# Delta layer of a decoder: the block inversion moved ahead of the state copy, eight wider loads for its result, the norm weight folded into Wo

### What does this kernel compute?

```python
h = silu(causal_conv(x, conv_w))
q, k = l2norm(h @ Wq), l2norm(h @ Wk); v = h @ Wv; g = h @ Wg
beta = sigmoid(h @ Wb)
for each chunk:                       # S is the state of the head
    kb = k * beta
    A = tril(kb @ k.T, -1)
    U = solve_triangular(eye + A, v * beta - kb @ S, lower=True)
    o = q @ S + tril(q @ k.T) @ U
    S = S + k.T @ U
rms = o * rsqrt(mean(o * o) + eps)
x1 = layernorm(x + (rms * norm_w * silu(g)) @ Wo)
```

### What does the change do?

VectorE runs `invert_quads` before `update_halves`, and the rest of the inversion before `copy_state` and `rest_of_v`. X and Y lie in one tile and one scratch tensor; eight loads, each with the blocks of both, take the place of sixteen. Wo's rows are scaled by `norm_w` once, on ScalarE ahead of the loop, and the multiplication of the gate by `norm_w` on GpSimd is gone. The gated rows are transposed into the other one of two PSUM banks, so that `merge_y` of half c waits for `at_low` of half c alone, and ScalarE does `att_high` before the first tap product.

```diff
-        normw = sb("normw", [P, DV])
+        normw = sb("normw", [P, 1])
-        xd = sb("xd", [P, NC * H1, P])
-        yd = sb("yd", [P, NC * H1, P])
+        xyd = sb("xyd", [P, 2 * NC * H1, P])
+        xd, yd = (xyd[:, i * NC * H1:(i + 1) * NC * H1, :] for i in range(2))
-        x_back, y_back = (io[n].rearrange("(g d) r j -> d r g j", d=NB) for n in ("inv", "invt"))
+        back = io["inverses"].rearrange("(g d) r j -> d r g j", d=NB)
...
-                sp.dma_start(io["inv"].rearrange("b r j -> b (r j)"), inv[:, 0:SB * SB]).then_inc(inv_out, 16)
-                sp.dma_start(io["invt"], invt[:, :, :]).then_inc(inv_out, 16)
+                sp.dma_start(io["inverses"][0:BLOCKS].rearrange("b r j -> b (r j)"), inv[:, 0:SB * SB]).then_inc(inv_out, 16)
+                sp.dma_start(io["inverses"][BLOCKS:2 * BLOCKS], invt[:, :, :]).then_inc(inv_out, 16)
                 for d in range(NB):
-                    sp.dma_start(xd[d * SB:(d + 1) * SB, :, d * SB:(d + 1) * SB], x_back[d]).then_inc(inv_in, 16)
-                    sp.dma_start(yd[d * SB:(d + 1) * SB, :, d * SB:(d + 1) * SB], y_back[d]).then_inc(inv_in, 16)
+                    sp.dma_start(xyd[d * SB:(d + 1) * SB, :, d * SB:(d + 1) * SB], back[d]).then_inc(inv_in, 16)
...
             def merge_tm(b, c):
-                pe.wait_ge(inv_in, times(b, 32 * NB))
+                pe.wait_ge(inv_in, times(b, 16 * NB))
             def merge_y(b, c):
-                after(pe, at_los, b, back=1)
+                after(pe, at_los, b, c + 1, 1)
             def transpose_att(b, c):
-                bk = bank[7 - 2 * c]
-                after(pe, gated, b, 2 * c + 2)
+                bk = bank[5 + 2 * c]
+                after(pe, gated, b, 3 + c)
...
             def weight_high(i):        # ScalarE
                 act.wait_ge(w_in[i], 16)
+                if i == 4:
+                    act.wait_ge(small_in, 16 * 5)
+                    act.activation(stages[i], stages[i], ACT.Copy, scale=normw[:, :]).then_inc(w_o_scaled, 1)
+                    act.wait_ge(w_o_scaled, 1)
...
                 copy_merge(b, 0)       # step, ScalarE
                 copy_merge(b, 1)
-                products(0)
                 if behind:
                     att_high(pb, 0)
                     att_high(pb, 1)
+                products(0)
...
                 taps_of(4)             # step, VectorE
+                if ahead:
+                    invert_quads(nb)
                 update_halves(b, 0)
                 update_halves(b, 1)
                 taps_of(5)
+                if ahead:
+                    invert_eights(nb)
+                    invert_blocks(nb, 0)
                 if behind:
                     normed(pb, np_, 1)
                 if ahead:
-                    invert_quads(nb)
-                    invert_eights(nb)
+                    invert_blocks(nb, 1)
                 copy_state(b)
-                if ahead:
-                    invert_blocks(nb, 0)
                 rest_of_v(b, par)
-                if ahead:
-                    invert_blocks(nb, 1)
...
-            def gate_weights(b, par, c):   # GpSimd, with its calls
-                after(pool, sgs, b, c + 1)
-                pool.tensor_tensor(heads(sgw[:, par, c, :]), heads(sgw[:, par, c, :]), bcast(normw[:, :].unsqueeze(1), [P, H1, DV]),
-                                   ALU.mult).then_inc(sgws.sem, 1)
```

More of the change, by code:

```diff
@@ L197, in delta_layer @@
         mbs = sig("mbs", NC)
-        sgws = sig("sgws", NC)
         ls = sig("ls", NC)
@@ L221, in delta_layer @@
         w_his = sem("w_his")
+        w_o_scaled = sem("w_o_scaled")
         w_los = sem("w_los")
@@ L272, in _ @@
             sp.dma_start(consts[:, :], io["consts"]).then_inc(small_in, 16)
-            sp.dma_start(normw[:, :], io["norm_w"].partition_broadcast(P)).then_inc(small_in, 16)
+            sp.dma_start(normw[:, :], io["norm_w"].rearrange("(p o) -> p o", o=1)).then_inc(small_in, 16)
             def load_xt(b, par):
@@ L691, in att_high @@
                 after(act, wo_s, b, c + 1, 1)
-                act.activation(at_hi[c][:, :, :], bank[7 - 2 * c][:, :].rearrange("p (k n) -> p k n", k=KT), ACT.Copy)\
+                act.activation(at_hi[c][:, :, :], bank[5 + 2 * c][:, :].rearrange("p (k n) -> p k n", k=KT), ACT.Copy)\
                    .then_inc(at_his.sem, 1)
@@ L906, in gate @@
                 after(dve, osqs, b, c + 1)
-                after(dve, sgws, b, c + 1)
+                after(dve, sgs, b, c + 1)
                 after(dve, om_s, b, c + 1)
@@ L918, in att_low @@
                 after(dve, at_his, b, c + 1)
-                dve.tensor_tensor(at_lo[c][:, :, :], bank[7 - 2 * c][:, :].rearrange("p (k n) -> p k n", k=KT),
+                dve.tensor_tensor(at_lo[c][:, :, :], bank[5 + 2 * c][:, :].rearrange("p (k n) -> p k n", k=KT),
                                   at_hi[c][:, :, :].bitcast(F32), ALU.subtract).then_inc(at_los.sem, 1)
@@ L1030, in _ @@
         def _(pool):
-            for x in (h_los, rns, mbs, sgws, ls, ybs, rrs, rss):
+            for x in (h_los, rns, mbs, ls, ybs, rrs, rss):
                 x.open(pool)
@@ L1104, in _ @@
             for c in range(NC):
-                gate_weights(b0, 0, c)
-            for c in range(NC):
                 norm_scales(b1, 1, c)
@@ L1122, in step @@
                     h_low(b2, par)
-                if ahead:
-                    gate_weights(nb, np_, 0)
-                    gate_weights(nb, np_, 1)
                 if ahead > 1:
@@ L2091, in decoder @@
     io["x2"] = nc.dram_tensor("x2_scratch", (B, L, D), F32, kind="Internal").ap()
-    for name in ("diag", "inv", "invt"):
-        io[name] = nc.dram_tensor(name + "_scratch", (BLOCKS, SB, SB), F32, kind="Internal").ap()
+    for name, n in (("diag", BLOCKS), ("inverses", 2 * BLOCKS)):
+        io[name] = nc.dram_tensor(name + "_scratch", (n, SB, SB), F32, kind="Internal").ap()
     delta_layer(nc, io)
```

### What does the profiler show before the change?

One profiled execution on the slowest core, in us unless ns is written; L12 is line 12 of the kernel. 1 busy time (PEld: TensorE's weight loads), 2 busy tenths in 40 slices (PEclk: granted clock), 3 DMA queues, 4 the chain that ended last, 5 costly groups with the idle time before them and its releaser, 6 DMA issues. The chain is left out here.

```text
span 2065.2 us, 40289 instructions
## 1 busy us (share of the span) xinstructions
PE 1825.6 (88%) x14248; PEld 1533.0 (74%) x14248; DVE 1180.8 (57%) x2059; ACT 698.0 (34%) x1449; POOL 505.8 (24%) x584
## 2 busy tenths in 40 slices
PE   3888888888888888758999999999977999999998
PEld 3777777777777777646777777777756988988887
DVE  4566666666666665434777777777754233233233
ACT  5344434443434342123434344443423111111111
POOL 3344434343434444220212122121210000000000
PEclk8899999999999999868999999999988999999999
DMA  4011111111111111035344454544505110010010
GB/s 131 20 30 40 40 38 38 38 38 28 38 38 38 38 38 29 26 119 139 99 128 122 117 143 104 129 115 117 129 22 192 40 41 26 35 41 31 30 41 21
DMA packets 167849, 137.75 MB, mean 67 GB/s; under 512 B 67056, under 2 KB 137840, under 8 KB 167792
## 3 DMA queue, kind: packets, MB, share of 16 engines
q1 hardware_dynamic: 167792, 137.00, 24.1%
HBM read 57.77 MB, written 28.31 MB: 42 GB/s over the span
## 5 line engine op out<-in xcount | busy, mean ns | idle before, releaser
L92 PE MATMUL f_bank<-f_xt_hi,f_w 128*128 128x256 f32 x1024 | 292.4, 286 | 1.8 <-DVE f_xt_lo L2010 1.8
L94 PE MATMUL f_bank<-f_xt_hi,f_w 128*128 128x256 f32 x1024 | 290.4, 284 | 0.0
L93 PE MATMUL f_bank<-f_xt_lo,f_w 128*128 128x256 f32 x1024 | 288.7, 282 | 0.0
L2020 DVE TENSOR_SCALAR f_hq<-f_bank,f_b 128x256 fp8e4<-128x256 f32 x128 | 61.8, 484 | 253.2 <-ACT f_hq L1976 252.5
L92 PEld LDWEIGHTS f_bank<-f_xt_hi,f_w 128*128 128x128 f32 x1024 | 194.0, 189 | 3.9 <-issue 2.1
L1976 ACT ACTIVATE f_hq<-f_bank,f_b 128x256 fp8e4<-128x256 f32 x128 | 60.6, 474 | 402.7 <-PE f_bank L94 402.7
L93 PEld LDWEIGHTS f_bank<-f_xt_lo,f_w 128*128 128x128 f32 x1024 | 194.7, 190 | 0.4
L94 PEld LDWEIGHTS f_bank<-f_xt_hi,f_w 128*128 128x128 f32 x1024 | 192.6, 188 | 0.0
L1652 DVE TENSOR_REDUCE c_mx<-c_bank 128x2 f32<-128x512 f32 x256 | 165.0, 686 | 36.7 <-PE c_bank L1402 36.0
L1567 ACT ACTIVATE c_pt<-c_bank 128x512 f32<-128x512 f32 x256 | 132.2, 613 | 91.2 <-PE c_bank L1419 91.2
L395 PE MATMUL d_bank<-d_yd,d_ells 128*128 128x128 f32 x256 | 59.7, 427 | 98.4 <-DMA d_yd<-invt_scratch 98.4
(11 more groups left out here) (225 smaller groups left out, 4707.2 us busy)
## 6 DMA issues: line engine op xcount, KB each, us to landing
c_kst<-c_k_hi SPq DMA_DIRECT2D x128, 128.0 KB, 2.3
c_qst<-c_q_hi SPq DMA_DIRECT2D x128, 128.0 KB, 3.4
d_xt<-in_xt SPq DMA_DIRECT2D x16, 518.0 KB, 4.5
d_xn<-in_x SPq DMA_DIRECT2D x16, 512.0 KB, 3.6
x_scratch<-d_xn SPq DMA_DIRECT2D x16, 512.0 KB, 2.8
c_xr<-x_scratch SPq DMA_DIRECT2D x16, 512.0 KB, 4.3
c_kst<-c_k_lo SPq DMA_DIRECT2D x64, 128.0 KB, 2.3
c_qst<-c_q_lo SPq DMA_DIRECT2D x64, 128.0 KB, 3.2
```

Source lines behind the costliest of these rows:

```text
L92: pe.matmul(out, lhi, rhi, start=first, stop=False)
L93: pe.matmul(out, lhi, rlo, start=False, stop=False)
L94: return pe.matmul(out, llo, rhi, start=False, stop=last)
L2020: dve.tensor_scalar(hq[:, par, m, :], bank[j % 4][:, L:2 * L], b1[:, m:m + 1], 0.0, ALU.add, ALU.max, saturate=False)\
```

### How fast was the old version?

| | us |
|---|---|
| time before, median of 3 runs | 2067.82 (2066.57 to 2073.03) |
| profiled execution: its time, its span | 2067.31, 2065.2 |
| TensorE matmuls busy | 1825.6 (88%) |
| VectorE busy | 1180.8 (57%) |
| ScalarE busy | 698.0 (34%) |
| GpSimd busy | 505.8 (24%) |
| TensorE `merge_tm` (L395) idle before it, all 16 batches | 98.4, released by the load of `yd` |

### Faster or slower?

The edit saved 6.8% of the run time.

The changed kernel takes 1928.23 us (median of 4 runs, 1926.6 to 1930.82) against 2067.86 us for the kernel before (2066.57 to 2073.03). The ratio is 0.9322, with a 95% interval of 0.9302 to 0.9341: 139.6 us less. The profiled execution has a span of 1927.5 us.

The account below looks back on a forecast made before the run. TensorE's path was taken to set the end, until its own work becomes the limit. Per batch 5.5 + 1.9 + 0.5 - 1.5 = 6.4 us, about 15 batches, 96 us, less 2: 1974 us, range 1942 to 2010.

Parts of the forecast that it names:

- The wait for the blocks: TensorE's idle time ahead of merge_tm, for inverted blocks from HBM: would vanish, 5.5 us a batch.
- the second wait: TensorE's 1.6 us a batch ahead of merge_y for the low part of the gated rows: would shrink, 0.5 us entered.
- The scaling of Wo: Added work in the prologue, ahead of the loop: perhaps 2 us, once.
- The clock: Half clock at merge_tm's sixteen matmuls: part would go, 3.79 us becoming some 1.9 us, gain 1.9 us a batch.
- The state copy: On VectorE, sliding behind the inversion: TensorE would wait 1 to 2 us a batch, entered as a 1.5 us loss.
- The way in which I saw the time end slower: TensorE idles about 7 us a batch for the late state copy, half clock mid-work: about 2085 us; slower given 0.03.
- the multiplication on GpSimd: Multiplying the gate by norm_w, removed by the change: claimed not on the path, no gain entered.

### Why was the prediction right in direction and too small in size?

**What was predicted.** I forecast a gain of 94 us (1974 us, range 1942 to 2010). The kernel gained 139.6 us and took 1928.23 us, below the range.

**The main cause.** Before, TensorE waited twice near the start of every step of the delta layer: ahead of the matmuls of `merge_tm` for the inverted blocks, and then ahead of those of `merge_y` for the low part of the gated rows. The chain to that low part stood behind a tap product on ScalarE and, in some steps, behind the load of `xt` (the input of the convolution) at the end of the same DMA queue. Behind the first wait TensorE's clock was granted at half (0.50), in some steps behind the second too. The change ends both waits, and TensorE now runs nearly without a gap: 98.4 us of idle time ahead of `merge_tm` fell to 2.6, 24.4 us ahead of `merge_y` to 3.2, and the matmuls themselves, as many as before, take 1788.4 us instead of 1825.6. Against that, the state copy costs 11.8 us more (the wait for it rose from 1.0 to 12.8). These four differences give 95.8 + 21.2 + 37.2 - 11.8 = 142.4 us, of which 139.6 were measured.

**It takes several parts.** With the wider loads alone the kernel took 2017.33 us, a gain of 51.0 us. With `att_high` (the step on ScalarE that makes the high part of the gated rows) ahead of the first tap product as well it took 1984.76, a gain of 84.9. With the other bank for the transposed rows and the weight fold too, that is, the whole change but for VectorE's order, it took 1961.05, a gain of 107.2. The order brings the last 32.4 us; alone, on the kernel before, it gained 40.1. So no part is the one that did it; the loads, the largest of those run one by one, hold about a third, and what a part is worth depends on which waits the others have left. The bank, the fold and `att_high` were not run alone on the kernel before, and the share of the bank was never parted from the rest.

**The wait for the blocks: right, and larger in total.** I had taken 5.5 us a step for it and argued that eight issues in place of sixteen save some 4 us and the order 2 to 3 us. The issues took 3.75 us, the blocks now land about 2.9 us before TensorE needs them, and the wait went. Over all 16 batches it was 95.8 us, where 15 times 5.5 are 83; the first three waited about 7 us and the last 10.1. With VectorE's order alone this wait fell by 80.9 us, 5 us a step, but 21.9 of them came back as waiting for the state copy.

**The step that failed: the second wait.** I had put what the wait for the low part of the gated rows would give at 0.5 us a step, because "its chain loses a tap product". I took its length from the trace as it stood, about 1.6 us a step. But it lies behind the first one in the same step, and it grows when the first shrinks: with the wider loads alone it rose from 24.4 us to 41.0, and with VectorE's order alone to 51.9. And the tap product that I counted as a short piece of work waited for the load of `xt`: 3.2 us in all before, 14.5 with the wider loads alone, 20.7 with VectorE's order alone. Moving `att_high` ahead of that product took the load off the path. On top of the wider loads it was worth 33.9 us (84.9 - 51.0), more than four times the 7.5 us that I had entered for the whole of this wait.

**Where the missing 46 us lie.** The second wait is the largest part, but not the whole: for it I had entered 7.5 us and 21.2 went, 13.7 more. The wait for the blocks gave 13.3 more than entered, the clock 8.7 more (37.2 for 28.5), and the state copy cost 10.7 less (11.8 for 22.5). All four erred to the same side. The scaling of Wo, entered with 2 us once, took 2.00 us on ScalarE.

**The clock: right where I looked, missed elsewhere, and not a term of its own.** I had entered 1.9 us a step for the half clock, 28.5 us, at `merge_tm` alone. The matmuls there became 27.2 us shorter (59.7 to 32.5), as forecast; those of all other lines became 10.0 us shorter, which I had put at nothing. That idle time is what cost them shows in the kernel before with TensorE kept busy by 44 filler calls ahead of `merge_tm`, matmuls whose result is overwritten: its other matmuls took 1788.6 us, as in the changed kernel, with nothing else altered (the kernel itself took 2107.21 us, as the filling took 160.3). But it was wrong to add the clock as if it were paid at its place. When seven wider filler calls took up most of that wait in the kernel before, `merge_tm` took 2.05 us in place of 3.79 and the kernel was 0.9% slower (2086.86 us): `merge_y` could start no earlier, and the half clock came there. The 37.2 us were gained because both waits went, not because one group of matmuls got its clock back.

**The state copy: right, and cheaper than forecast.** I expected TensorE to wait 1 to 2 us a step for it. It waits 0.8 us (11.8 us more over 15 steps). With GpSimd's multiplication of the gate put back in the changed kernel it waits 23.0 us, the 1.5 us a step that I had entered: nearly all that I had too high here is what I had missed on GpSimd. The way in which I saw the time end slower, some 7 us a step of such waiting, did not come near.

**GpSimd: wrong.** I wrote that the multiplication on GpSimd was not on the path. With it put back in the changed kernel the time was 1942.72 us, so its removal holds 12.7 us. No engine's wait ended on the multiplication itself, but the last large product of the inversion on VectorE took 1645 ns in the mean beside it and 1190 ns without it, and the state copy, for which TensorE waits, now stands behind that product: the wait was 23.0 us with the multiplication and 12.8 without. The Trainium skill, "SBUF — State Buffer", section "SBUF: two separate sides", says that GpSimd and VectorE take turns at one pair of ports, which a VectorE operation with two inputs in SBUF needs, and that whichever comes second waits for the whole of the other's instruction. The trace agrees: in that run such a product started at 454.74, GpSimd's multiplication ended at 455.96, and the product at 457.04, 1.08 us later, where a product of this size took 1.05 us at 451.23 in the same step. One such delay is left in the changed kernel: the first large product of the inversion takes 2098 ns in the mean there and took 1049 in the kernel before. In one step of the changed kernel it ran from 399.77 to 402.90, beside GpSimd's subtraction for the low part of `h` (399.61 to 402.00). It stands ahead of the state copy too; what its removal would give was not run.

### What carries over to other kernels?

When a step has two waits in a row, price the second one as it will be once the first is gone: look for what else its chain hangs on, above all a load that is issued last on the same queue, and ask when that load lands. An instruction of an in-order engine that waits for such a load should not stand ahead of work that others wait for, however short it is. And a clock that falls with idle time is no separate sum: in these runs it came back only where the idle time went, and it moved when the idle time did. Work that is taken off one engine can shorten another's, where both run at the same time; look at the durations of what ran beside it before calling it off the path.

### What did the runs show of the hardware?

After the same idle time the clock did not always do the same. With the wider loads and `att_high` first, TensorE was idle for about 2.2 us ahead of `merge_tm` in nearly every step, and the sixteen matmuls took 2.05 us in some steps (granted clock 1.00 from 587 to 589 us) and up to 3.31 us in others (0.50 from 446.4 to 448.7); after 5.5 us of idle time and more, in the kernel before, they took 3.4 to 3.8 us in every step.

What the wider loads of the blocks saved was issue time. Successive issues on SyncE's queue were 0.47 us apart, whether a load moved 8 KB (sixteen of them) or 16 KB (eight), and the median time from issue to landing was 1.8 and 2.1 us.

A few dozen added matmul instructions in a loop can bring more instruction loads. With 22 filler calls (44 matmul instructions that add nothing to the output) in each of the two steps of the loop body, one instruction queue carried 82 packets instead of 35, 0.77 MB more, and 23 single issues of block loads took over 0.8 us, up to 1.75, where the kernel before had two. With 7 wider calls a step there were 35 packets again, and no block load took so long to issue. The Trainium skill, "Runtime: NRT & Kernel Launch", section "Instruction fetch mechanics", says that instructions come in blocks of 16 KiB and that a taken branch to a block that is no longer held is fetched again. The trace agrees with the block size (0.77 MB in 47 packets are 16.4 KB each); which loop was fetched again, it does not show.
